# Second layer with h1 as weights, third layer on VectorE, and another order of the last layers in a recommendation tower

**Profiler page.** One profiled execution on the slowest core, in us unless ns is written; L12 is line 12 of the kernel. 1 busy time (PEld: TensorE's weight loads), 2 busy tenths in 40 slices (PEclk: granted clock), 3 DMA queues, 4 the chain that ended last, 5 costly groups with the idle time before them and its releaser, 6 DMA issues.

```text
span 104.6 us, 3642 instructions
## 1 busy us (share of the span) xinstructions
PE 95.8 (92%) x1571; PEld 81.9 (78%) x1571; DVE 58.0 (55%) x122; ACT 52.3 (50%) x103; POOL 66.4 (63%) x72
## 2 busy tenths in 40 slices
PE   3999577999899999999999998999999799997991
PEld 3866354878678889899889897996999599986980
DVE  4499867999999996799114022522211820216232
ACT  4699959669999719906004241341123343233210
POOL 3677877887778777787777777777777773000000
PEclk9999999999999999999999999999999999999999
DMA  1899999999289999512221212221211121000000
GB/s 25 235 296 301 334 340 328 354 353 343 82 193 310 372 266 246 172 50 50 56 56 50 55 52 67 60 60 52 55 52 56 50 56 50 6 0 6 0 0 1
DMA packets 8576, 14.36 MB, mean 137 GB/s; under 512 B 2114, under 2 KB 5166, under 8 KB 8561
## 3 DMA queue, kind: packets, MB, share of 16 engines
q1 hardware_dynamic: 6571, 10.06, 30.9%
q0 software_dynamic: 1984, 4.07, 14.2%
q10 hardware_dynamic: 6, 0.01, 0.0%
HBM read 14.13 MB, written 0.00 MB: 135 GB/s over the span
## 4 chain that ended last, share of the span: by engine, by line
PE 67%; POOL 10%; ACT 7%; issue 7%; DVE 5%; DMA 2%; POOLq 0%; ACTq 0%; DVEq 0%
PE ps L823 12%; PE ps L847 11%; POOL rows L283 10%; PE ps L772 7%; PE ps L898 7%; PE ps L814 7%; PE ps L792 7%; PE ps L796 6%; PE ps L775 6%; ACT hi L369 4%; PE ps L840 3%; ACT onehot L394 2%; PE ps L835 2%; DMA ids_sb<-in_ids_gather 2%; PE ps L905 2%
## 5 line engine op out<-in xcount | busy, mean ns | idle before, releaser
L283 POOL DMA_INDIRECT rows<-in_gather_tables,index x62 | 65.4, 1054 | 19.9 <-issue 18.0
L772 PE MATMUL ps<-onehot,hi 128*128 128x512 f32 (+4 forms) x60 | 23.1, 392 | 2.6 <-DVE onehot L553 2.3
L775 PE MATMUL ps<-onehot,lo 128*128 128x512 f32 (+4 forms) x60 | 22.5, 379 | 0.3 <-DVE lo L536 0.2
L421 ACT ACTIVATE feat<-ps 128x384 f32<-128x384 f32 (+2 forms) x17 | 8.4, 505 | 23.2 <-PE ps L814 23.1
L553 DVE TENSOR_SCALAR onehot<-ids_rep,row_no 128x1024 fp32r<-128x1024 int32 (+2 forms) x28 | 17.0, 651 | 2.6 <-ACT ids_rep L359 1.3
L792 PE MATMUL ps<-onehot,hi 128*128 128x256 f32 (+1 forms) x64 | 16.6, 297 | 0.2 <-DVE onehot L569 0.2
L772 PEld LDWEIGHTS ps<-onehot,hi 128*128 128x128 f32 (+2 forms) x60 | 11.4, 190 | 6.7 <-DVE onehot L553 4.1
L536 DVE TENSOR_TENSOR lo<-raw,hi 128x1024 fp32r<-128x1024 f32 (+2 forms) x17 | 14.8, 873 | 1.8 <-ACT hi L369 1.0
L796 PE MATMUL ps<-onehot,lo 128*128 128x256 f32 (+1 forms) x64 | 15.7, 282 | 0.0
L775 PEld LDWEIGHTS ps<-onehot,lo 128*128 128x128 f32 (+2 forms) x60 | 11.3, 188 | 3.0 <-DVE lo L536 1.4
L369 ACT ACTIVATE hi<-raw 128x1024 fp32r<-128x1024 f32 (+2 forms) x17 | 12.7, 775 | 1.8 <-DMA raw<-in_tbl 1.8
(11 more groups left out here) (53 smaller groups left out, 88.7 us busy)
## 6 DMA issues: line engine op xcount, KB each, us to landing
raw<-in_tbl SPq DMA_DIRECT2D x8, 448.0 KB
ids_rep<-in_ids_oh SPq DMA_DIRECT2D x4, 512.0 KB, 6.2
rows<-in_gather_tables,index POOLq DMA_INDIRECT x62, 3.6
w_pairs_sb<-in_w_pairs SPq DMA_DIRECT2D x1, 702.0 KB
raw<-in_tbl SPq DMA_DIRECT2D x3, 192.0 KB
raw<-in_tbl SPq DMA_DIRECT2D x4, 128.0 KB, 2.5
raw<-in_tbl SPq DMA_DIRECT2D x2, 256.0 KB, 4.3
w_dense_sb<-in_w_dense SPq DMA_DIRECT2D x1, 512.0 KB
```

Of the source, the lines that this page charges most:

```text
L283: pool.indirect_dma_start(out=rows[:, u % ROW_BUFS, m, :], out_offset=None, in_=gather_tables, in_offset=bass.IndirectOffsetOnAxis(ap=inde ...
L772: nc.tensor.matmul(out, hi[0:k, RING_AT[i] + c], matrix, start=(c == 0), stop=False)
L775: last = nc.tensor.matmul(out, lo[0:k, RING_AT[i] + c], matrix, start=False, stop=(c == CHUNKS[i] - 1))
```

**Old kernel.**

| what | us |
|---|---|
| median of 3 runs | 106.31 (106.26 to 106.43) |
| the profiled execution, its own time | 106.4 |
| its span in the profile | 104.6 |
| TensorE matmuls busy | 95.8 (92%) |
| VectorE busy | 58.0 (55%) |
| ScalarE busy | 52.3 (50%) |
| GpSimd busy | 66.4 (63%) |
| granted TensorE clock | 1.0 |

**Computes.**

```python
# B=512 samples, D=128, 26 embedding tables, F = 27 features, all float32
e = stack([tbl_f[ids[:, f]] for f in range(26)], axis=1)          # (512, 26, 128)
combined = concatenate([dense[:, None, :], e], axis=1)            # (512, 27, 128)
inter = einsum('bfd,bgd->bfg', combined, combined)[:, iu, ju]     # 351 pairs f<g
h = concatenate([dense, inter, dense], axis=1)                    # (512, 607)
h = maximum(h @ W_top1 + b_top1, 0)                               # (512, 512)
h = maximum(h @ W_top2 + b_top2, 0)                               # (512, 256)
y = h @ W_top3                                                    # (512, 1)
```

**Modification.** Layer 2 takes h1 as the stationary operand and `w2` as the moving one: four matmuls of 256 columns a tile instead of eight of 128, with the result's samples on partitions, all in `ps_mlp`. Bias and relu of layer 2 and the whole of layer 3 are two VectorE instructions a tile (`y_bias`, `y_sum`) that read `b2` and `w3` copied to all partitions by the loads; ScalarE has no part in layer 2 any more, and layer 3 leaves TensorE. Results are one column a tile, and each column is stored when it is ready. Samples are put in their plain order when `pairsT` is written, no longer when `y` is, and `dense_t` is in plain order too. The pitch of `feat` is 27 instead of 32 elements. On TensorE, layer 1 of tiles 1 and 2 is split around products, and layer 2 of tile 2 is split by half its contraction around the last products.

```diff
@@ buffers
-        dense_t = dense_sb.rearrange("d t (s q) -> d t s q", s=S)
+        dense_t = dense_sb
-        feat = sb("feat", [P, TILES, Q, S, FP])
+        feat = sb("feat", [P, TILES, Q, S, F])
-        w3_sb = sb("w3_sb", [P, M2])
+        w3_rep = sb("w3_rep", [P, P, M2])
-        b2_sb = sb("b2_sb", [P, M2])
+        b2_rep = sb("b2_rep", [P, P, M2])
-        y_sb = ids_rep[0:1, 0, 0, :]
+        y_sb = sb("y_sb", [P, TILES])
@@ sync
-            sp.dma_start(w3_sb[:, :], w3).then_inc(w23_landed, 16)
-            sp.dma_start(b2_sb[:, :], b2).then_inc(w23_landed, 16)
-            sp.wait_ge(y_out, TILES)
-            sp.dma_start(y.rearrange("b o -> o b"), y_sb[:, :]).then_inc(y_stored, 16)
-            sp.wait_ge(y_stored, 16)
+            sp.dma_start(w3_rep[:, :, :].rearrange("b p m -> b (p m)"),
+                         w3.rearrange("p m -> (p m)").partition_broadcast(P)).then_inc(w23_landed, 16)
+            sp.dma_start(b2_rep[:, :, :].rearrange("b p m -> b (p m)"),
+                         b2.rearrange("p m -> (p m)").partition_broadcast(P)).then_inc(w23_landed, 16)
+            for t in range(TILES):
+                sp.wait_ge(y_out, t + 1)
+                sp.dma_start(y[t * P:(t + 1) * P, :], y_sb[:, t:t + 1]).then_inc(y_stored, 16)
+            sp.wait_ge(y_stored, 16 * TILES)
@@ scalar: dense_evacuate; h2_first_half and its four calls are gone
-                nc.scalar.activation(dense_t[:, :, :, :].rearrange("d t s q -> d t q s"),
-                                     ps_dense.rearrange("d (t q s) -> d t q s", t=TILES, s=S), ACT.Copy).then_inc(dense_out, 1)
+                nc.scalar.activation(dense_t[:, :, :], ps_dense.rearrange("d (t b) -> d t b", b=P), ACT.Copy).then_inc(dense_out, 1)
@@ vector: zt_evacuate
-                    nc.vector.tensor_copy(pairsT[:, a:b, :], ps_zt[0:PC, a * P:b * P]
-                                          .rearrange("p (c b) -> p c b", b=P)).then_inc(zt_out, 1)
+                    nc.vector.tensor_copy(pairsT[:, a:b, :].rearrange("p c (q s) -> p c s q", s=S),
+                                          ps_zt[0:PC, a * P:b * P].rearrange("p (c s q) -> p c s q", c=b - a, s=S)
+                                          ).then_inc(zt_out, 1)
@@ vector: h2_second_half and y_evacuate become y_bias and y_sum
-                nc.vector.tensor_scalar(h2[:, 1, :], ps_zt[:, 0:P], b2_sb[:, 1:2], 0.0,
-                                        ALU.add, ALU.max).then_inc(h2b_out, 1)
-                nc.vector.tensor_copy(y_sb[0:1, t * P:(t + 1) * P].rearrange("o (q s) -> o s q", s=S),
-                                      ps_mlp[0:1, 0:P].rearrange("o (s q) -> o s q", s=S)).then_inc(y_out, 1)
+            def y_bias(t):
+                dve.wait_ge(layer2_done, t + 1)
+                ...
+                nc.vector.tensor_tensor(h2[:, :, :], ps_mlp[:, 0:H2].rearrange("b (m p) -> b m p", m=M2),
+                                        b2_rep[:, :, :].rearrange("b p m -> b m p"), ALU.add).then_inc(h2_out, 1)
+            def y_sum(t):
+                dve.wait_ge(h2_out, t + 1)
+                nc.vector.scalar_tensor_tensor(h2[:, :, :], h2[:, :, :], 0.0, w3_rep[:, :, :].rearrange("b p m -> b m p"),
+                                               ALU.max, ALU.mult, accum_out=y_sb[:, t:t + 1]).then_inc(y_out, 1)
@@ vector: order of the last two tiles
             h1_second_half(2)
-            h2_second_half(2)
             turn(3)
             pack_diagonals(3)
+            y_bias(2)
             zt_evacuate(3)
-            y_evacuate(2)
+            y_sum(2)
             h1_second_half(3)
-            h2_second_half(3)
-            y_evacuate(3)
+            y_bias(3)
+            y_sum(3)
@@ tensor: waits for a free bank
-                    pe.wait_ge(h2b_out, t)              # zt_transpose
+                    pe.wait_ge(h1b_out, t * M1 // 2)
-                    pe.wait_ge(y_out, t)                # layer1_first_half, and layer2 of the last tile
+                    pe.wait_ge(h2_out, t)
@@ tensor: layer2 (layer3 is gone)
-                for m in range(m0, m1):
-                    for c in range(M1):
-                        ...
-                        last = nc.tensor.matmul((ps_mlp, ps_zt)[m][:, 0:P], w2_sb[:, c, m * P:(m + 1) * P],
-                                                h1[:, c, :], start=(c == 0), stop=(c == M1 - 1))
+                for c in range(c0, c1):
+                    ...
+                    last = nc.tensor.matmul(ps_mlp[:, 0:H2], h1[:, c, :], w2_sb[:, c, :],
+                                            start=(c == 0), stop=(c == M1 - 1))
@@ tensor: order
             unit_transpose(12)
-            layer3(0)
             zt_transpose(1)
             gram_products(2, 1)
             unit_transpose(13)
             layer1_first_half(1)
-            layer1_second_half(1)
             unit_transpose(14)
             gram_products(2, 2)
-            layer2(1, 0, 1)
+            layer1_second_half(1)
             gram_products(2, 3)
-            layer2(1, 1, 2)
-            layer3(1)
+            layer2(1)
             unit_transpose(15)
+            unit_transpose(16)
             zt_transpose(2)
-            unit_transpose(16)
             layer1_first_half(2)
             unit_transpose(17)
             gram_products(3, 0)
-            layer1_second_half(2)
             unit_transpose(18)
             gram_products(3, 1)
-            layer2(2, 0, 1)
+            layer1_second_half(2)
             unit_transpose(19)
             unit_transpose(20)
             gram_products(3, 2)
-            layer2(2, 1, 2)
+            layer2(2, 0, 2)
             gram_products(3, 3)
+            layer2(2, 2, 4)
             last_layer1_dense(range(M1))
             zt_transpose(3)
-            layer3(2)
             last_layer1_pairs()
             layer2(3)
-            layer3(3)
```

More of the change, by code:

```diff
@@ L219, in tower @@
         h1a_done, h1b_done, h1a_out, h1b_out = sem("h1a_done"), sem("h1b_done"), sem("h1a_out"), sem("h1b_out")
-        h2a_done, h2b_done, h2a_out, h2b_out = sem("h2a_done"), sem("h2b_done"), sem("h2a_out"), sem("h2b_out")
+        layer2_done, h2_out = sem("layer2_done"), sem("h2_out")
         gathers_issued = sem("gathers_issued")
-        y_done, y_out, y_stored = sem("y_done"), sem("y_out"), sem("y_stored")
+        y_out, y_stored = sem("y_out"), sem("y_stored")
         def slot_of_all_rows(slot, b0, b1):
@@ L447, in h1_first_half @@
                 last.then_inc(h1a_out, 1)
[L449 to L453, removed]
             nc.scalar.dma_start(ids_rows[:, :], ids_oh[0:SPREAD, :]).then_inc(ids_rows_landed, 16)
@@ L509, in _ @@
             unit_evacuate(11)
-            h2_first_half(0)
             unit_evacuate(12)
@@ L514, in _ @@
             unit_evacuate(14)
-            h2_first_half(1)
             pack_tile(2)
@@ L521, in _ @@
             unit_evacuate(18)
-            h2_first_half(2)
             unit_evacuate(19)
@@ L526, in _ @@
             h1_first_half(3)
-            h2_first_half(3)
         @block.vector
@@ L616, in let_gathers_in @@
                 dve.wait_ge(gathers_issued, n)
-            def h2_second_half(t):
-                dve.wait_ge(h2b_done, t + 1)
+            def y_bias(t):
+                dve.wait_ge(layer2_done, t + 1)
                 if t == 0:
                     dve.wait_ge(w23_landed, 48)
-                nc.vector.tensor_scalar(h2[:, 1, :], ps_zt[:, 0:P], b2_sb[:, 1:2], 0.0,
-                                        ALU.add, ALU.max).then_inc(h2b_out, 1)
-            def y_evacuate(t):
-                dve.wait_ge(y_done, t + 1)
-                nc.vector.tensor_copy(y_sb[0:1, t * P:(t + 1) * P].rearrange("o (q s) -> o s q", s=S),
-                                      ps_mlp[0:1, 0:P].rearrange("o (s q) -> o s q", s=S)).then_inc(y_out, 1)
+                else:
+                    dve.wait_ge(y_out, t)
+                nc.vector.tensor_tensor(h2[:, :, :], ps_mlp[:, 0:H2].rearrange("b (m p) -> b m p", m=M2),
[4 more added lines that the diff above has]
+                                               ALU.max, ALU.mult, accum_out=y_sb[:, t:t + 1]).then_inc(y_out, 1)
             for at in EDGE_CHUNKS:
@@ L727, in _ @@
             h1_second_half(0)
-            h2_second_half(0)
-            y_evacuate(0)
+            y_bias(0)
             zt_evacuate(1)
+            y_sum(0)
             h1_second_half(1)
@@ L733, in _ @@
             pack_diagonals(2)
-            h2_second_half(1)
-            y_evacuate(1)
+            y_bias(1)
             zt_evacuate(2)
+            y_sum(1)
             h1_second_half(2)
-            h2_second_half(2)
             turn(3)
             pack_diagonals(3)
+            y_bias(2)
             zt_evacuate(3)
-            y_evacuate(2)
+            y_sum(2)
             h1_second_half(3)
-            h2_second_half(3)
-            y_evacuate(3)
+            y_bias(3)
+            y_sum(3)
         @block.tensor
@@ L840, in layer1_dense @@
```

(21 more changed lines are left out.)

**After the run.** The changed kernel took 119.11 us (median of 4 runs, 117.42 to 121.23) against 106.28 us before. The profiled execution is 11.0 us slower than that of the kernel before (106.40 us), not 2.6 us faster. The times of the changed kernel lie 3.8 us apart, those of the kernel before 0.2 us.

The account below looks back on a forecast made before the run. From 64 us to the last products TensorE was taken as the bound, then the chain turn, pack, transpose, layers. Last products 2.6 us earlier, with later savings and the dearer store, summed to 2.6 us less: 103.7 us, range 102.8 to 105.1.

Parts of the forecast that it names:

- the last store: Final store to y: 128 pieces of 4 bytes instead of one row, estimated 0.4 us more.
- The strongest way to the other side: Four-byte stores land 2 us later and TensorE waits for evacuations at every tile: 106.8 us; chance of slower 0.05.
- The computation: Work up to the last VectorE step: last products 2.6 us earlier, last layer 2 saves 0.15, closing steps 1.2 to 0.95.
- The earlier end of the last products: TensorE before the last products: 3.0 us of work removed or moved, against about 0.2 of new waits; about 2.6 us earlier.
- 0.2 us of new waits: TensorE before the last products: about 0.2 us of new waits for evacuations in the denser order.
- the 2.3 us of slack that the prediction read: Last gather: rows land at 89.15 us, TensorE needs them at about 91.4; gathers then begin to bind.
- The stretch from the last products to layer 2: After the last products: moved half and dense part fill the idle stretch to within 0.1 us; even overall.
- The strided writes of `pairsT`: After the last products: writing pairsT with strides costs about 0.1 us.
- Layer 2 at the end: Last tile's layer 2: eight passes of about 0.22 us instead of sixteen of about 0.12, saving 0.15 us.
- the two VectorE steps that replace three short ones: From the end of the last layer 2 to the store: 1.2 us in all becomes an estimated 0.95 us.

**Why the prediction was wrong.**

The main cause of the measured outcome is the four column stores, each 128 four-byte pieces into 512 neighbouring bytes. Between profiled executions, 106.40 us before becomes 104.64 with the change's computation and a store of rows (-1.76), then 110.06 when only tile 3's result is stored, as a column (+5.42), and 117.42 when the columns of tiles 0 to 2 are stored along the way too (+7.36). Two steps of the prediction failed: the price of the last store, and the three earlier stores, which had no term.

- **The last store was forecast 0.4 us dearer than the single row.** It was 6 us dearer. The span ends 7.6 to 7.8 us after the column's issue; the row of before took 1.55 us, and four rows of 512 bytes took 1.5. The estimate took the number of pieces into account and not where they land. The same number of four-byte pieces spread 4096 bytes apart in another tensor was waited for 1.8 us, against 7.1 when they were neighbours.
- **The first three stores had no term in the sum at all.** No engine of the program waits for them, but they share the DMA engines with the gathers and with the instruction blocks, which the profile lists as packets of a queue of their own. One such store, added to the kernel before, made it 3.15 us slower; spread over distant places it cost nothing (ratio 1.000). In the changed kernel the three cost 7.4 us, 7.1 of them before the last VectorE step: 3.4 us from a stop of 4.25 us before VectorE's `turn(2)`, 1.2 from a lower clock behind it, and 2.5 from a second stop of 1.6 us, inside a group of products, and small gaps after it. VectorE stood although its products had ended at about 79.5 us, and TensorE stood where no wait is. Beside the first stop one instruction packet took 5.1 us, from 78.45 to 83.55 us, where with rows stored it took 0.9, and VectorE went on at 83.78; a packet of 1.6 us ended at 93.11, and TensorE went on at 93.16. That the two engines waited for these packets is inferred from the times; the profile does not name the waiter. With the one column store added to the kernel before, TensorE stopped for 1.9 us with no such packet on its way, so for that stop the cause between store and engine stays open. The gathers themselves are named only once, in a wait of TensorE of 1.1 us that ends at 82.91 us, before VectorE goes on. The Trainium skill, page "DMA: Bandwidth & Descriptors", section "Back-pressure in remote DMA", says of copies between cores that stalled writes also stall the source engine's other queues. These traces show the like for a store to device memory: the gathers' share of the engines went from 19.6% to 83.3% beside one column store.
- **The clock was not in the sum.** It was 1.0 throughout before. In the changed kernel it fell to 1.2 GHz after TensorE had idled for most of 82 to 86 us, and averaged 0.71 from 84 to 89 us; this is the 1.2 us above. In the kernel before with one column store it fell after 1.9 us of idling and stayed at half from 82 to 85 us, which cost 0.9 us. It is a consequence of the stores, since it stayed at 1.0 with rows.
- **The strongest way to the other side named the right suspect with the wrong size.** It had the four-byte stores land 2 us later, and asked for waits at every tile besides. The last one landed 6 us later. Of the earlier ones it had only the landing and not what they do to other queues, and the waits for evacuations were small (1.0 us for pairs and 0.3 us for features with rows stored).
- **The computation was forecast to reach its last VectorE step 3.0 us earlier** (2.6 before the last products, 0.15 in layer 2, 0.25 in the last steps). With rows stored it is 2.4 us, 100.60 against 103.02 us, so this part was right in kind and somewhat large. The next four points divide the missing 0.6 us.
- **The earlier end of the last products was forecast as 2.6 us.** Without column stores it is 94.23 - 91.95 = 2.28 us. The forecast had 0.2 us of new waits before them; there are 0.3 us for features and 0.3 more for pairs. Behind them unit 20 is transposed at 89.08 us where it was at 91.30, and TensorE does not wait for its rows: of the 2.3 us of slack that the prediction read, 2.2 were used.
- **The stretch from the last products to layer 2 was forecast as even, and is 0.25 us longer.** Half a layer 2 (1.06 us) and the dense part (0.89) do fill the idle time while VectorE turns and packs, but the transposes begin 1.96 us after the products where they began after 1.74. Layer 3 of tile 2 no longer stands before the pairs. The last pairs take 3.18 us where they took 2.91.
- **The strided writes of `pairsT` were forecast at 0.1 us at the last tile and are dearer.** The piece of 117x128 takes 384 ns instead of 292, the one of 117x256 takes 626 instead of 415, 0.3 us together. TensorE's waits for them sum to 1.0 us from 60 us on, where they were 0.2. How much of the missing 0.6 us this makes was not tested by itself.
- **Layer 2 at the end was forecast 0.15 us shorter, and the two VectorE steps that replace three short ones at 0.95 us.** Layer 2's eight passes take 1.74 us instead of 1.84 on the chain, 0.22 us each as estimated. The two steps take 0.9 us (99.70 to 100.60 with the row store), against 1.2 before.

**What to carry to other kernels.**

A store's price is not its bytes and not even its number of pieces: look at where the pieces land. A column of single elements into neighbouring addresses should be turned into rows on the chip first; here a transpose and a copy of 0.6 us saved 5.4 us at the end, their own cost taken off, and 7.4 in the middle. A store that nobody waits for can still stop the kernel, when gathers or instruction blocks share its engines, so it belongs in the sum when it is issued in a busy stretch. Where a stall shows no wait of the program, compare the DMA queues' shares in the microseconds before it with those of a run without the store, and look for an instruction packet that ends where the stall ends. And a busy sum that did not change is no proof that the work did not: here passes at a lower clock filled up at least part of the 2.0 us of work that the change had taken away.

**What the runs showed of the hardware that was not expected.**

- 128 four-byte writes into 512 neighbouring bytes take about 7 us to complete (SyncE waited 7.1, 7.1 and 6.8 us in three kernels), while their own packets take 1.2% of the engines over 7 us. The same writes 4096 bytes apart, in another tensor: 1.8 us.
- One instruction packet took 5.1 us beside such a store, and 0.9 us without it; VectorE, with its operands ready since 79.5 us, started 0.2 us behind its end.
- The Trainium skill, page "DMA: Bandwidth & Descriptors", section "Specifications", names 512 B as the least size of a transfer for full rate, with a read-modify-write below it. These runs add that the size alone decides little here: of two stores with the same four-byte pieces, the one into neighbouring places cost 3.15 us and the spread one nothing.
- The pitch of 27 elements in `feat` made ScalarE's copies of two elements at a time into it slower: 128x1024 took 1456 ns instead of 1128. Copies of four at a time got faster, 680 ns instead of 786 for 128x512. What the pitch cost or gave the kernel was not tested by itself.
